# Loading the last 16 target tiles as parts of 6, 2, 4, 2, 1 and 1 tiles

## What was changed

The last two bands, not only the last, are loaded in parts: 6 and 2 tiles, then 4, 2, 1 and 1. Every part has chunks of WIDE // wide blocks of 512 rows, so a chunk of the six-tile part holds one block (1.5 MB, in rows of 3 KB) and the others hold 2 MB; there are 36 chunks in place of 32. One table places their packs in eleven slots. A pair's search waits until every chunk that covers its tiles has been copied out.

```diff
-LAST = (4, 2, 1, 1)
+TAPER = (6, 2, 4, 2, 1, 1)
...
-    LAST_ORDER = ((0, 2, 2, 3), (3, 4, 5, 5), (5, 7, 7, 8), (8, 9, 10, 10), (10, 11, 12, 12), (12, 13, 13, 14), (14, 15, 15, CHUNKS))
+    FULL = BANDS - sum(TAPER) // WIDE
+    TAPER_ORDER = ((0, 2, 3, 4), (4, 6, 7, 8), (8, 10, 11, 12), (12, 14, 15, 16),
+                   (16, 18, 18, 19), (19, 20, 21, 21), (21, 23, 23, 24), (24, 26, 26, 27),
+                   (27, 29, 30, 31), (31, 32, 32, 33), (33, 34, 35, 36))
...
-            at, counts = 0, [16 * (BANDS - 1) * CHUNKS // RING] * RING
-            n = (BANDS - 1) * CHUNKS
-            for wide in LAST:
+            at, counts = FULL * WIDE, [16 * FULL * CHUNKS // RING] * RING
+            n = FULL * CHUNKS
+            for wide in TAPER:
                 blocks = WIDE // wide
...
+        def covering(tiles):
+
+            return 1 + max(chunk.n for chunk in taper if chunk.at_tile < tiles)
...
-            with sp.Fori(1, BANDS - 1) as band:
+            with sp.Fori(1, FULL) as band:
...
-                rows_of = ring[:, n % RING].rearrange("p (s t m) -> p s t m", s=blocks, t=ROWS)
+                rows_of = ring[:, n % RING, 0:blocks * ROWS * wide * P].rearrange("p (s t m) -> p s t m", s=blocks, t=ROWS)
...
-            bands(pe, slot, BANDS - 2 - FIRST_BANDS - (BANDS - FIRST_BANDS) % 2)
-            for band in range(BANDS - 2 - (BANDS - FIRST_BANDS) % 2, BANDS - 2):
-                for pair in range(BP):
-                    slot(Pair(band, band % 2, pair), band * BP + pair)
-
-            here = [Pair(BANDS - 2, BANDS % 2, pair) for pair in range(BP)]
-            here += [Pair(BANDS - 1, (BANDS - 1) % 2, pair) for pair in range(BP)]
-            for at, (first, before_steps, before_spread, between) in zip(here, LAST_ORDER):
-                pack_last(first, before_steps)
+            bands(pe, slot, FULL - 1 - FIRST_BANDS)
+
+            here = [Pair(band, band % 2, pair) for band in range(FULL - 1, BANDS) for pair in range(BP)]
+            for at, (first, before_steps, before_spread, between) in zip(here, TAPER_ORDER):
+                pack_taper(first, before_steps)
                 steps(at)
-                pack_last(before_steps, before_spread)
+                pack_taper(before_steps, before_spread)
                 spread(at, 0)
-                pack_last(before_spread, between)
+                pack_taper(before_spread, between)
                 spread(at, 1)
                 sum_edges(lagged(at, 2))
...
-                if at.band == BANDS - 1 if isinstance(at.band, int) else False:
-                    tiles = at.pair * PAIR + (PAIR if part is None else part + 1)
-                    dve.wait_ge(S["codes_kept"], (BANDS - 1) * CHUNKS + tiles * CHUNKS // WIDE)
+                if at.band >= FULL if isinstance(at.band, int) else False:
+                    tiles = q * PAIR + (PAIR if part is None else part + 1)
+                    dve.wait_ge(S["codes_kept"], covering(tiles))
```

More of the change, by code:

```diff
@@ L61, in wait @@
         engine.wait_ge(self.sem, self.base + (self.n if n is None else n))
-class LastChunk(NamedTuple):
+class TaperChunk(NamedTuple):
     n: int
@@ L124, in gat_kernel @@
     EDGE_BUFFERS = 4
-    assert BP % EDGE_BUFFERS == 0 and CHUNKS % RING == 0 and sum(LAST) == WIDE and LAST[-2:] == (1, 1)
-    assert len(LAST_ORDER) == 2 * BP - 1 and LAST_ORDER[BP - 1][1] >= CHUNKS // 2
+    assert BP % EDGE_BUFFERS == 0 and CHUNKS % RING == 0 and sum(TAPER) % WIDE == 0 and TAPER[-2:] == (1, 1)
+    assert len(TAPER_ORDER) == (BANDS - FULL + 1) * BP - 1 and (FULL - 1 - FIRST_BANDS) % 2 == 0
     X_PARTS = 4
@@ L314, in sums_of, with taper_chunks @@
             return ps_edge[:, part, 0:VAL]
-        def last_chunks():
-            at, counts = 0, [16 * (BANDS - 1) * CHUNKS // RING] * RING
-            n = (BANDS - 1) * CHUNKS
-            for wide in LAST:
+        def taper_chunks():
+            at, counts = FULL * WIDE, [16 * FULL * CHUNKS // RING] * RING
+            n = FULL * CHUNKS
+            for wide in TAPER:
                 blocks = WIDE // wide
+                assert at // WIDE == (at + wide - 1) // WIDE
                 for block in range(0, BLOCKS_IN, blocks):
                     counts[n % RING] += 16 * blocks
-                    yield LastChunk(n, at, wide, block, blocks, counts[n % RING])
+                    yield TaperChunk(n, at, wide, block, blocks, counts[n % RING])
                     n += 1
                 at += wide
-        last_band = list(last_chunks())
-        assert len(last_band) == CHUNKS
+        taper = list(taper_chunks())
+        assert len(taper) == TAPER_ORDER[-1][-1]
+        def covering(tiles):
+            return 1 + max(chunk.n for chunk in taper if chunk.at_tile < tiles)
         def waited(engine):
@@ L395, in _ @@
                     load(band, c)
-            for n, at_tile, wide, block, blocks, _ in last_band:
+            for i, (n, at_tile, wide, block, blocks, _) in enumerate(taper):
                 sp.wait_ge(S["packed"], n - RING + 1)
-                behind = n - IN_FLIGHT - (BANDS - 1) * CHUNKS
-                if behind < 0:
+                if i < IN_FLIGHT:
                     landed(n - IN_FLIGHT)
                 else:
-                    sp.wait_ge(ring_in[(n - IN_FLIGHT) % RING], last_band[behind].landed)
-                at_target = ((BANDS - 1) * WIDE + at_tile) * P
-                rows_of = ring[:, n % RING].rearrange("p (s t m) -> p s t m", s=blocks, t=ROWS)
+                    sp.wait_ge(ring_in[(n - IN_FLIGHT) % RING], taper[i - IN_FLIGHT].landed)
+                rows_of = ring[:, n % RING, 0:blocks * ROWS * wide * P].rearrange("p (s t m) -> p s t m", s=blocks, t=ROWS)
                 for s in range(blocks):
-                    sp.dma_start(rows_of[:, s], adj[(block + s) * BLOCK:(block + s + 1) * BLOCK, at_target:at_target + wide * P]
+                    sp.dma_start(rows_of[:, s], adj[(block + s) * BLOCK:(block + s + 1) * BLOCK, at_tile * P:(at_tile + wide) * P]
                                  .rearrange("(p t) m -> p t m", p=P)).then_inc(ring_in[n % RING], 16)
@@ L506, in pack_chunk @@
                 blocks = WIDE // wide
-                halves = ring[:, k].bitcast(BF16).rearrange("p (s t b m e) -> p s t b m e", s=blocks, b=wide, m=P, e=2)
+                halves = ring[:, k, 0:blocks * ROWS * wide * P].bitcast(BF16).rearrange("p (s t b m e) -> p s t b m e", s=blocks, b=wide, m=P, e=2)
                 for s in range(blocks):
@@ L521, in pack, with pack_taper @@
                 pack_chunk(c % RING, c % STAGES, WIDE)
-            def pack_last(first, last):
-                for chunk in last_band[first:last]:
+            def pack_taper(first, last):
+                for chunk in taper[first:last]:
                     n = chunk.n
@@ L670, in keep_codes, with keep_taper_codes @@
                                ).then_inc(S["codes_kept"], 1)
[L672 to L676, removed]
+            def keep_taper_codes(first, last):
+                for n, at_tile, wide, block, blocks, _ in taper[first:last]:
+                    band, first_tile = at_tile // WIDE, at_tile % WIDE
+                    if first_tile == 0 and block == 0:
+                        act.wait_ge(S["codes_free"], (band - 1) * BP)
                     act.wait_ge(S["packed"], n + 1)
-                    nc.scalar.copy(codes[:, (BANDS - 1) % 2, at_tile:at_tile + wide, block * CPC:(block + blocks) * CPC],
-                                   ps_codes[:, n % STAGES, 0:STAGED].rearrange("p (b n) -> p b n", b=wide)
+                    nc.scalar.copy(codes[:, band % 2, first_tile:first_tile + wide, block * CPC:(block + blocks) * CPC],
+                                   ps_codes[:, n % STAGES, 0:wide * blocks * CPC].rearrange("p (b n) -> p b n", b=wide)
                                    ).then_inc(S["codes_kept"], 1)
@@ L750, in slot @@
                             store(lagged(at, 3))
[L752 to L759, removed]
+            bands(act, slot, FULL - 1 - FIRST_BANDS)
+            here = [Pair(band, band % 2, pair) for band in range(FULL - 1, BANDS) for pair in range(BP)]
+            for at, (first, before_steps, before_spread, between) in zip(here, TAPER_ORDER):
+                keep_taper_codes(first, before_steps)
                 exponentials(lagged(at, 2))
                 keep_steps(at)
-                keep_last_codes(before_steps, before_spread)
+                keep_taper_codes(before_steps, before_spread)
                 keep_edges(at, 0)
-                keep_last_codes(before_spread, between)
+                keep_taper_codes(before_spread, between)
                 keep_edges(at, 1)
@@ L1090, in _ @@
             dve.wait_ge(S["biased"], GROUPS)
[L1091 to L1095, removed]
+            bands(dve, slot, FULL - 1 - FIRST_BANDS)
+            here = [Pair(band, band % 2, pair) for band in range(FULL - 1, BANDS) for pair in range(BP)]
             for at in here[:-1]:
```

## The program it belongs to

```python
h = jnp.maximum(_layernorm(x, axis=-1), 0.0)
h_prime = (h @ weight.T).reshape(n, heads, f_out)
alpha_src = jnp.sum(h_prime * att_src, axis=-1)
alpha_dst = jnp.sum(h_prime * att_dst, axis=-1)
C = alpha_src[None, :, :] + alpha_dst[:, None, :]
adj_t = adj_matrix.T[..., None]
tau = adj_t * jnp.exp(jnp.maximum(0.2 * C, C))
tau_sum = jnp.sum(tau, axis=1, keepdims=True)
z = jnp.einsum('mnh,nhf->mhf', adj_t * (tau / tau_sum), h_prime)
out = x + z.reshape(n, heads * f_out) + bias
```

## The kernel as it stood

| what | before |
|---|---|
| time, median of 3 runs | 866.85 us (866.79 to 869.8) |
| profiled execution, its own time | 866.16 us |
| profiled execution, span | 864.3 us |
| TensorE busy / weight loads | 497.6 us (58%) / 474.6 us (55%) |
| VectorE busy | 492.0 us (57%) |
| GpSimd busy | 449.2 us (52%) |
| ScalarE busy | 183.2 us (21%) |
| adjacency queue q1 | 273.75 MB, 84.1% of 16 engines |
| chain that ended last | DMA 77%, VectorE 6%, TensorE 5% |

### Profiler output for the unedited kernel

The page is one execution under the profiler, slowest core; times in us unless marked ns, Lnnn a source line. Parts: engine busy times, 40 slices in busy tenths (PEclk is TensorE's granted clock), DMA queues, the critical chain, the costliest instruction groups (busy, mean ns, idle before and its releaser), DMA issues.

```text
span 864.3 us, 18067 instructions
## 1 busy us (share of the span) xinstructions
PE 497.6 (58%) x6161; PEld 474.6 (55%) x6161; DVE 492.0 (57%) x2055; ACT 183.2 (21%) x375; POOL 449.2 (52%) x422
## 2 busy tenths in 40 slices
PE   0456526556676647556656646664755656677743
PEld 0355426456575547455655636564655556667643
DVE  4632136462775377643865286644856188788852
ACT  1121202222122212121222212211212222232210
POOL 1243301743565636741765547651765457777673
PEclk9996555676566667666777667666777768778777
DMA  8999999999999999999999999999999999999221
GB/s 239 404 398 402 396 402 405 388 393 399 397 389 385 386 401 384 376 393 366 386 381 385 394 397 380 391 384 378 376 388 378 393 378 364 344 296 294 50 55 33
DMA packets 119032, 305.31 MB, mean 353 GB/s; under 512 B 11255, under 2 KB 44951, under 8 KB 118928
## 3 DMA queue, kind: packets, MB, share of 16 engines
q1 hardware_dynamic: 96624, 273.75, 84.1%
q0 software_dynamic: 13600, 26.21, 9.7%
q10 hardware_dynamic: 8720, 4.20, 1.7%
HBM read 299.69 MB, written 8.65 MB: 357 GB/s over the span
## 4 chain that ended last, share of the span: by engine, by line
DMA 77%; DVE 6%; PE 5%; issue 4%; SPq 3%; POOL 2%; ACT 2%; POOLq 0%; DVEq 0%; ACTq 0%
DMA ring<-in_adj 76%; PE ps_edge L552 3%; POOL gathered L459 2%; SPq L354 1%; DMA gathered<-node_table,src_idx 1%; ACT edge_rows L721 1%; ACT of_target L712 1%; SPq L382 0%; SPq L356 0%; DVE rest L936 0%; DVE bit L929 0%; PE ps_edge L567 0%; DVE codes_left L901 0%; DVE top_at L899 0%; DVE bit_at L961 0%
## 5 line engine op out<-in xcount | busy, mean ns | idle before, releaser
L459 POOL DMA_INDIRECT gathered<-node_table,src_idx x384 | 413.6, 1077 | 326.0 <-DVE src_idx L1006 157.1
L512 PE MATMUL ps_codes<-pack_w,ring 128*128 128x22 bf16 x4096 | 123.5, 176 | 197.9 <-DMA ring<-in_adj 197.9
L512 PEld LDWEIGHTS ps_codes<-pack_w,ring 128*128 128x128 bf16 x4096 | 119.6, 101 | 206.6 <-issue 136.9
L552 PE MATMUL ps_edge<-row_steps,of_target 128*128 128x149 f32 x768 | 183.6, 417 | 43.2 <-ACT edge_rows L721 31.0
L552 PEld LDWEIGHTS ps_edge<-row_steps,of_target 128*128 128x128 f32 x768 | 165.0, 291 | 53.4 <-issue 39.5
L567 PE MATMUL ps_sum<-gathered,edge_rows 128*128 128x132 f32 x744 | 94.1, 285 | 10.2 <-DVE gathered L1032 10.2
L567 PEld LDWEIGHTS ps_sum<-gathered,edge_rows 128*128 128x128 f32 x744 | 93.4, 202 | 10.4 <-DVE gathered L1032 10.4
L721 ACT COPY edge_rows<-ps_edge 128x894 f32<-128x894 f32 x64 | 57.9, 904 | 169.0 <-PE ps_edge L552 169.0
L895 DVE MAX8 top_code<-codes 128x8 f32<-128x352 f32 x64 | 30.4, 515 | 107.9 <-ACT codes L668 107.9
L668 ACT COPY codes<-ps_codes 128x176 f32<-128x176 f32 x112 | 34.4, 307 | 235.5 <-PE ps_codes L512 227.2
L1032 DVE TENSOR_TENSOR gathered<-gathered 128x1536 f32<-128x1536 f32 (+1 forms) x33 | 56.4, 1710 | 1.1
(11 more groups left out here) (122 smaller groups left out, 594.0 us busy)
## 6 DMA issues: line engine op xcount, KB each, us to landing
ring<-in_adj SPq DMA_DIRECT2D x112, 2048.0 KB
ring<-in_adj SPq DMA_DIRECT2D x16, 1024.0 KB
ring<-in_adj SPq DMA_DIRECT2D x16, 512.0 KB
ring<-in_adj SPq DMA_DIRECT2D x32, 256.0 KB
gathered<-node_table,src_idx POOLq DMA_INDIRECT x384, 2.6
out<-z_out ACTq DMA_DIRECT2D x31, 128.0 KB
node_table<-gathered POOLq DMA_DIRECT2D x12, 264.0 KB, 7.0
const_sb<-in_consts SPq DMA_DIRECT2D x1, 631.0 KB, 8.8
```

What stands on the lines that cost most here:

```text
L459: pool.indirect_dma_start(gathered[:, u, b, 0:ROW], None, table[:, :], bass.IndirectOffsetOnAxis(src_idx[:, u, b:b + 1], 0), bounds_check= ...
L512: last = pe.matmul(ps_codes[:, stage, at_code:at_code + CPC], halves[:, s, t, b, :, 1], pack_w[:, t, :], start=(t == 0), stop=(t == ROWS - 1))
L552: last = pe.matmul(ps_edge[:, e // 3, (e % 3) * LW:(e % 3 + 1) * LW], of_target[:, b, e * P:(e + 1) * P], row_steps[:, u, b, ROW_AT:], sta ...
```

## On the chip

New time over old: 0.9921, so faster.

| what | before | after |
|---|---|---|
| time, median of 7 runs | 866.79 us (865.12 to 869.8) | 859.72 us (859.24 to 862.58) |
| ratio to before, 95% interval | | 0.9921 (0.9904 to 0.9938) |
| profiled execution, its own time | 866.16 us | 859.36 us |
| profiled execution, span | 864.3 us | 857.6 us |
| VectorE / GpSimd busy | 492.0 / 449.2 us | 491.3 / 446.4 us |

The account below looks back on a forecast made before the run. The adjacency stream bounds until about 800 us, then the chain of pairs; starting 23 us earlier, but with the stream ending 7 us later, the last search comes 4.5 us earlier: 862.2 us, range 856.5 to 867.5.

Parts of the forecast that it names:

- the sum had one term: Whole kernel: only the parts were priced, last search 4.5 us earlier than 813.98 us, what follows it staying.
- The earlier start: Seventh band: its first six tiles come as a part of their own, so its first pair starts about 23 us earlier.
- the seventh band as what set the end: End of the kernel before: set by when the seventh band is complete, pairs following every 16.6 us, not by the last bytes.
- The last tile's search: End of the last band: last search starts at about 809.5 us, 4.5 us earlier than 813.98 us.
- the end of the stream: Adjacency stream, last bytes: ends 7 us later, at 807 us, with the last pack and its copy 2.5 us behind.
- What the parts cost the stream: Adjacency stream: narrower rows and gathers beside them put its end 7 us later.
- The wait in the middle: Eighth band's first pair: waits some 9 us for a pack standing behind the sums of the slot before.
- the 23 us cover it: Eighth band's first pair: the seventh band's 23 us earlier start covers the wait of some 9 us.
- The rates of narrow rows: Seventh band's last two tiles, in 1 KB rows: 8.4 MB at 307 GB/s, 27 us in place of 23.
- the 27 us: Seventh band's last two tiles: load time of 8.4 MB at 307 GB/s, in place of 23 us.

## Looking back

### Why the prediction was right, and what it missed

**The forecast and its cause.** It was 862.2 us, 4.6 us below before, all of it from the parts: six tiles of the seventh band can be searched 23 us earlier, and the stream then takes most of that back. The time was 859.72 us, 7.1 us below. Two causes stand behind that, not one. The parts make 3.0 to 4.3 us: a later measurement of the change gave 860.83 us beside 863.78 us for the kernel before with only VectorE's loop shortened (3.0 us), and with the old parts in the new table 3.3 of a gain of 7.6 us were left (4.3 us). VectorE's loop makes the other 3.3 to 4.6 us: the kernel before with nothing but VectorE's loop left two bands earlier measured 0.9951 (0.9933 to 0.9969), 4.6 us faster, and with the loop left four bands earlier 0.9915 (0.9894 to 0.9936), 7.2 us, while the kernel before against itself measured 0.9994. By the intervals of these ratios each share is known to some 2 us, so that both have a part is shown, and which is larger is not.

**The step that failed: the sum had one term.** It read the change as a matter of parts and packs and passed over the lines by which VectorE's written-out slots begin earlier. They begin two bands earlier, not one as is said beside the diff: its loop, two bands to a turn, ran over the second to the seventh band and now ends with the fifth, one turn fewer. That term, put at nothing, is about as large as the one that was priced.

**The earlier start, and the seventh band as what set the end: right.** The seventh band's first search moved from 690.25 to 666.36 us, 23.9 us where 23 were forecast. With the old parts in the new table it went back to 689.92 us and the last tile's search to 815.37 us. And where only VectorE's loop was left four bands earlier, the seventh band's first search came 7.4 us earlier and the kernel ended 7.2 us earlier.

**The last tile's search: right in place, by luck.** Forecast were 807 us for the end of the stream and, 2.5 us behind it for the last pack and its copy, 809.5 us for the search. In the traces the last chunk landed at 805.2 us, its pack began at 805.35 us and the search at 808.76 us. What the parts cost the stream was priced about right: the last chunk landed at 798.9 us with the old parts in the new table, so the parts cost 6.3 us where 7 were forecast. In the kernel before it landed at 800.7 us, and the 2 us between are put down to the loop, for with only VectorE's loop left two bands earlier it landed at 798.4 us (second executions of the kernel before and of the changed one have it at 801.5 and 806.4 us). But the stream's last bytes were not what the search waited for: with half of the last tile's loads left out the last chunk landed at 799.1 us, yet the time was 860.68 us, 0.9914, the ratio that the change had in a later set, and the search stood at 809.65 us. What set it is the chain of pairs that restarts at 749.42 us with the eighth band: three steps to the last pair at 801.89 us, 17.5 us each where before had 16.6, and 6.9 us to its second tile. The two limits lie close together: in the traced execution with the last pack of the four tiles moved earlier the last chunk landed at 808.6 us, and there the search did wait 1.47 us for its codes.

**The wait in the middle: seen, but put down to the wrong thing and too small.** It was forecast as some 9 us, made by the order of the slots. It was 13.32 us, and all but some 2.7 us of it is the stream's: the chunk landed some 2.7 us before its pack began, and with the pack moved one place earlier, ahead of a spread and the sums, the pack waited 3.16 us for its landing and the search began at 749.24 us, as before the move. And "the 23 us cover it" is not how it went: the lead of 22.6 us at the seventh band's last pair (741.43 to 718.88 us in the two timelines) shrank to 8.3 at the eighth's first (757.68 to 749.42 us), and to 5.2 at the last.

**The rates of narrow rows: the 27 us came out, by luck.** The seventh band's last two tiles, 8.4 MB in 1 KB rows, were priced at 307 GB/s, 27 us, from a stretch of the kernel before at 753 to 774 us. That stretch holds 1 KB rows only up to 764 us (334 GB/s) and 512 byte rows behind (279 GB/s), and its rate counts the gathers too. After the change the 1 KB rows ran at 344 GB/s from 664 to 691 us; 8.28 MB of that were the matrix, which is again 307 GB/s and 27 us. Splitting the four tiles into two and two as well showed what limits the change: the eighth band began 8 us earlier (741.15 us), but TensorE then stood for landings, the third pair began 4.9 us later (788.20 us) and the last pack 6 us later (811.62 us), and the time went to 866.19 us, 0.9977.

**What stays open.** How a turn of VectorE's loop slows the kernel is shown only in part. In the traces the transfers dip to 292 to 344 GB/s for 5 to 10 us where the loop turns, while VectorE has nothing to do, and run at 382 to 405 GB/s there once the turn is written out; instruction transfers fall from 35 to 31 and 26. One dip is worth 1.3 us, so two of them make 2.6 of the 7.2 us that four bands out of the loop gave. The rest was not located beyond this: it is gained ahead of the seventh band's first search, which came 7.4 us earlier, most of it between the fourth band's (2.7 us) and the sixth's (7.2 us). That the transfers of instructions make the dips rests on a coincidence in time and count and is not proved, and a single traced execution differs from the next by a microsecond or two in when a band lands. The Trainium skill, "Runtime: NRT & Kernel Launch", section "Instruction fetch mechanics", says that a taken branch to code outside the window that is held forces a transfer of the target before execution goes on. The counts of 35, 31 and 26 agree with it; that the other transfers slow down meanwhile is this case's measurement, and VectorE itself, idle there, shows no stall.

### What to carry to other kernels

When the end of a kernel is a chain that starts once a block has landed, a smaller block starts it earlier, but every part that the chain will need next has to land in time too: follow the lead from part to part, here 24 us, then 8, then 5, and price narrow rows by the rate of a stretch that has them. List everything that a diff moves, down to how many bands each engine's loop runs: a side effect was worth about as much here as the purpose. And run the old sizes in the new code; without that, half of a gain would have been put down to the wrong cause.

### What the runs showed of the hardware

- Writing out bands of a loop on an engine that is not the limit made the kernel faster: two bands 4.6 us, four bands 7.2 us, though VectorE was idle for some 17 us at these turns (17.39 us before the fourth band, 17.30 before the sixth). What could be seen of it is in the transfers: 344 and 292 GB/s at the loop's turns against 396 and 382 to 405 GB/s without them, the same way in all ten traced executions.
- Narrower rows went with lower rates at every step, all transfers counted: 383 to 391 GB/s with rows of 4 KB (four bands of the kernel before, 211 to 594 us), 374 GB/s with 3 KB rows (594 to 666 us after the change, where before had 384 with 4 KB rows), 344 GB/s with 1 KB rows (664 to 691 us after the change) and 279 GB/s with 512 byte rows (774 to 805 us). The Trainium skill, "DMA: Bandwidth & Descriptors", section "Specifications", gives 512 bytes as the least transfer for line rate; here transfers of 512 bytes moved 279 GB/s, so the measurement decides.
